# Attention's entry: other PSUM banks for the first scores, and the last norm's steps in other places

## The diff under test

The rings of PSUM banks for attention are no longer fixed numbers. They are set when attention's first matmuls are issued: the two banks of the masked convolution's last pair become the rings T (transposed probabilities) and pos (position taps), and the scores take four of the other six. The first values and queries use the scores' ring in place of o and pos. The last half's group means are issued right behind the first scores in place of w = 1. On VectorE the variance comes at the end of w = 0, the coefficient at w = 2, and the four normalisations at w = 3 to 6, one in each, in place of all at w = 2. No arithmetic is changed.

```diff
--- before.py
+++ after.py
@@ -646,8 +646,14 @@
 
 
 
-            ring.update(S=[0, 1, 2, 3], T=[4], M=[5], pos=[6], o=[7])
-            claimed.update(S=0, T=0, M=0, pos=0, o=0)
+            last_het = []
+
+            def rings3():
+
+                last_het[:] = [where[("het", CH - 1, b)] for b in range(2)]
+                others = [n for n in range(8) if n not in last_het]
+                ring.update(S=others[:4], M=others[4:5], o=others[5:], T=last_het[:1], pos=last_het[1:])
+                claimed.update(S=0, T=0, M=0, pos=0, o=0)
 
             def queries3(j, kind="M"):
                 pe.wait_ge(xn_ready[j // 2], 3 * NG + 2 * (j % 2) + 2)
@@ -752,8 +758,9 @@
                 mm(bank(n, 0, HW), wt("pW"), opp[:, t % 2, :], start=True, stop=True).then_inc(y3out_mm, 1)
 
             def start3():
-                keys_values3(0, "o")
-                queries3(0, "pos")
+                rings3()
+                keys_values3(0, "S")
+                queries3(0, "S")
 
             steps = {"norm": group_means, "ctx": context, "gate": gates, "taps": tap_sums, "conv": shift_taps,
                      "y1": y1, "y2": y2, "y3": y3, "mlp1": channel_mlp1,
@@ -765,6 +772,7 @@
                     steps[name](*at)
 
             scores3(0)
+            group_means(3, 1, "o")
             pe.wait_ge(diag_ready, 3)
             for w in range(NT + STEPS_MORE):
                 t, r = divmod(w, 4)
@@ -791,8 +799,6 @@
                     block3_v(2 * j + 1, "M")
                 if j < CH and 0 <= r8 - pos_step(j) < 5:
                     block3_pos(j, r8 - pos_step(j))
-                if w == 1:
-                    group_means(3, 1, "o")
 
 
         @block.vector
@@ -891,6 +897,15 @@
 
                     dve.wait_ge(y1out_mm, NP)
                     later_norm(3, g, lambda t: xn3[:, t, :])
+
+            def last_norm(w):
+
+                if w == 0:
+                    gn_variance(3, 1)
+                if w == 2:
+                    gn_coefs(3, 1)
+                if 3 <= w < 3 + NG:
+                    gn_apply(3, NG + w - 3, xn3[:, NG + w - 3, :])
 
 
             def apply2(g):
@@ -1262,8 +1277,7 @@
                     values_in(w - 1)
                 if r8 == 7 and j + 1 < CH:
                     values_in(2 * (j + 1))
-                if w == 2:
-                    norm(3, 1)
+                last_norm(w)
 
 
         @block.scalar
```

## What the kernel has to compute

```python
# block 4, area attention with 8 heads of 8 channels, 4 areas of 64 pixels for each image
q, k, v = conv1x1_bn(group_norm(x))          # one 1x1 convolution with a batch norm each
s = (q . k) * 8 ** -0.5                      # by head and area, 64 x 64
o = softmax(s) @ v
o = o + bn(depthwise_conv5x5(v))
x = x + bn(conv1x1(o))
```

## The kernel as it stood

| | before |
|---|---|
| time, median of 3 | 277.26 us (276.88 to 278.17) |
| span of the profiled execution | 276.1 us |
| TensorE matmuls busy | 219.0 us, 79% |
| VectorE busy | 189.2 us, 69% |
| ScalarE busy | 130.0 us, 47% |
| GpSimd busy | 35.3 us, 13% |
| matmuls, of 2424 | 512 of them L735 (probabilities x values), 20.5 us |
| largest on VectorE | L1199 22.0 us and L1192 21.9 us, 32 each |

### Its profile

The page is one execution under the profiler, slowest core; times in us unless marked ns, Lnnn a source line. Parts: engine busy times, 40 slices in busy tenths (PEclk is TensorE's granted clock), DMA queues, the critical chain, the costliest instruction groups (busy, mean ns, idle before and its releaser), DMA issues. The chain is left out here.

```text
span 276.1 us, 6285 instructions
## 1 busy us (share of the span) xinstructions
PE 219.0 (79%) x2424; PEld 138.4 (50%) x2424; DVE 189.2 (69%) x521; ACT 130.0 (47%) x326; POOL 35.3 (13%) x64
## 2 busy tenths in 40 slices
PE   0388898755599869988739995699889959998963
PEld 0246674424375646677516753345544634464641
DVE  2563433457689599198994866774868597779892
ACT  1025268822254467899700232466457355633510
POOL 1832000000100100000012440490020010000000
PEclk9997899997599999999977999789979999999985
DMA  6910000000000000000000005344024005400011
GB/s 226 419 45 2 1 0 4 0 0 2 0 0 0 4 0 0 2 1 5 1 0 2 2 2 119 71 102 93 5 71 110 15 0 118 113 22 23 2 28 48
DMA packets 8237, 11.46 MB, mean 42 GB/s; under 512 B 1552, under 2 KB 7824, under 8 KB 7952
## 3 DMA queue, kind: packets, MB, share of 16 engines
q1 hardware_dynamic: 8208, 11.07, 14.1%
HBM read 4.77 MB, written 1.05 MB: 21 GB/s over the span
## 5 line engine op out<-in xcount | busy, mean ns | idle before, releaser
L1456 ACT ACTIVATE region<-psum 128x512 f32<-128x512 f32 x32 | 19.0, 594 | 23.9 <-PE psum L717 23.6
L1192 DVE TENSOR_REDUCE smax<-psum 128x8 f32<-128x512 f32 x32 | 21.9, 684 | 11.2 <-PE psum L707 11.1
L1450 ACT ACTIVATE region<-region 128x512 f32<-128x512 f32 x32 | 20.1, 628 | 19.4 <-DVE region L1199 19.4
L1508 POOL TENSOR_TENSOR small<-small 128x4 f32<-128x4 f32 x8 | 8.1, 1018 | 150.6 <-DVE small L837 150.6
L717 PEld LDWEIGHTS psum<-const,region 128*128 128x128 f32 x128 | 14.3, 145 | 19.4 <-issue 10.2
L689 PE MATMUL psum<-region,w 128*32 128x512 f32 x160 | 23.0, 648 | 1.1 <-ACT v_pad L1435 1.0
L1199 DVE TENSOR_TENSOR region<-psum,smax 128x512 f32<-128x512 f32 x32 | 22.0, 688 | 0.6
L717 PE MATMUL psum<-const,region 128*128 128x128 f32 x128 | 21.1, 289 | 1.5 <-ACT region L1456 1.5
L735 PE MATMUL psum<-region 128*64 128x18 f32 x512 | 20.5, 214 | 0.0
L735 PEld LDWEIGHTS psum<-region 128*64 128x64 f32 x512 | 17.4, 137 | 5.2 <-issue 5.2
L641 PE MATMUL psum<-xn_pad,weight 64*64 64x256 f32 x288 | 17.9, 385 | 0.0
(11 more groups left out here) (171 smaller groups left out, 468.6 us busy)
## 6 DMA issues: line engine op xcount, KB each, us to landing
region<-v_pad SPq DMA_DIRECT2D x64, 80.0 KB, 2.1
weight<-weight_in SPq DMA_DIRECT2D x1, 1568.0 KB, 10.9
const<-const_in SPq DMA_DIRECT2D x1, 1042.0 KB, 7.6
X<-x SPq DMA_DIRECT2D x4, 256.0 KB, 4.4
out<-xn_pad SPq DMA_DIRECT2D x16, 64.0 KB, 2.0
weight<-weight_in SPq DMA_DIRECT2D x1, 918.0 KB, 5.1
const<-const_in SPq DMA_DIRECT2D x1, 64.0 KB, 3.3
param<-param_in SPq DMA_DIRECT2D x1, 43.0 KB, 2.5
```

The source lines that it names most:

```text
L1192: v.tensor_reduce(smax[:, w, :], src, X_AXIS, ALU.max).then_inc(smax_ready, 1)
L1450: a.activation(e3[:, u % NE, :], s_sub[:, u % NE, :], ACT.Exp, scale=HD ** -0.5).then_inc(e3_ready, 1)
L1456: a.activation(e3T[:, u % NE, :], bank(where[("e3T", u)]), ACT.Copy).then_inc(e3T_ready, 1)
```

## Expected

Around attention's entry the prediction took the masked convolution's end, VectorE, then TensorE as bounds. It summed 0.2 us (copies), 0.0 us (spreading) and some 0.3 us (clock) to about 0.5 us: 276.8 us, range 275.0 to 278.0 us.

## On the chip

Run time went down by 1.2%.

The changed kernel takes 273.89 us (median of 4 runs, 273.36 to 274.46) beside 277.40 us before (4 runs, 276.88 to 278.17): a ratio of 0.9876, with a 95% interval of 0.984 to 0.9912. The two profiled executions have spans of 276.1 and 271.8 us. Of these 4.3 us, 1.1 us are there before the change acts: the first taps of the convolution's last pair started at 161.30 us before and at 160.17 us after, through code that is the same. A second execution of the kernel before had it at 160.27 us.

The account below looks back on a forecast made before the run.

Parts of the forecast that it names:

- VectorE takes up the scores only some 0.8 us sooner: Attention's entry: VectorE's last statistics run until 169.25 us, so its first softmax starts about 0.8 us sooner, not 1.2 us.
- moving the variance ahead leaves only 0.2 us: Before the second softmax step: variance instructions (about 0.55 us) go first, so value copies freeing TensorE's bank come 0.2 us sooner.
- the relief of VectorE by the spreading ends in a wait for TensorE: Between third and fourth softmax steps: the 3.6 us taken off VectorE end in a wait for TensorE, gaining 0.0 us.
- the term for TensorE's clock: TensorE's slow clock, about 176 to 181 us: a chance that it falls on less work, counted as some 0.3 us.
- that the stretch begins earlier and covers the scores too: Strongest way to slower: scores take 2.2 us, not 1.12; some 1.5 us more, 278.8 us; slower by over 0.5%: 0.10.
- that it shrinks: Alternative outside the sum: TensorE's slow stretch at the entry shrinks instead, and some 2 us would be won.
- faster by over 0.5%: The whole kernel gets more than 0.5% faster: chance 0.29, beside 0.61 for within 0.5%.
- TensorE's own work sets the time behind the entry: Behind the entry TensorE is the limit: in 184 to 192 us it is busy for 8.00 of 8.00 us.

## Afterwards

### Why the prediction was wrong

The forecast was 276.8 us, about 0.5 us faster; measured were 273.89 us, 3.5 us faster.

The main cause of the outcome is the one wait of 1.22 us that the new banks take away: TensorE no longer waits for ScalarE to read out the convolution's last pair before it makes attention's first scores. With that wait alone put back into the changed kernel it took 277.78 us, 1.0011 of before; with only the banks changed, and the norm as before, it took 274.58 us, 0.9892; with only the norm's steps in their new places 278.52 us, 1.0012. Counted from the start of the convolution's last pair, the first scores start 1.28 us sooner (at 7.53 and 6.25 us). From there to the end the changed kernel's trace is 3.19 us shorter, so the earlier start is less than half of it. The rest lies in half-clock stretches, stretches in which TensorE's granted clock is 0.50 (1.2 GHz) in place of 1.00 (2.4 GHz). The points below tell it, by traces of single executions; times at which work starts are counted from the same place.

- Foreseen was that VectorE takes up the scores only some 0.8 us sooner, since its statistics come first: right (8.76 and 7.87 us, 0.89).
- Foreseen was that moving the variance ahead leaves only 0.2 us when the value copies free TensorE's bank: the mechanism is right, the size too small. The keys of the second pair started 0.45 us sooner; with the banks alone, where the variance is not ahead, 0.91 us.
- Foreseen was that the relief of VectorE by the spreading ends in a wait for TensorE, 0.0 us: nearly right. VectorE waited 3.56 us for the second tile's scores, and the spread norm without the banks won nothing. With the banks TensorE would wait 0.62 us for the norm, which the spreading saves, and 0.35 us are given back since GpSimd, held up by the spread normalisations, copies the next values late. The forecast had left GpSimd out.
- The step that failed is the term for TensorE's clock, "some 0.3 us as a chance that the slow stretch falls on less work". By the traces the half-clock stretches are worth most of 3.08 us (1.51 and 1.57 us, in this point and the next). The prediction took the stretch as bound to the work (keys and values, a transpose, position taps). It is not: as long as before (6.8 us), it moved and lay from 170.8 to 177.6 us in place of 175.4 to 182.2 us, so more of it fell into the wait for the value copies (5.21 us of TensorE's work in it, 6.16 before), and position taps and the second tile's scores ran at 1.20 and 1.12 us, in place of 1.94 and 1.70 us. From the keys to the transpose of the third softmax step after them (step 2) this and the end of the wait for VectorE's norm gave 1.51 us. The prediction had named both outcomes beside its sum: that the stretch begins earlier and covers the scores too (278.8 us), and that it shrinks (some 2 us won). It did begin earlier, but ended at 177.6 us, ahead of the scores at 178.45 us, and what came is near the second, which the 0.29 for "faster by over 0.5%" allowed for.
- A whole term was missing: before, the granted clock was 0.50 again from 202.7 to 206.1 us, some 30 us behind the entry, where the code is the same in both kernels. After, it was 1.00 in 200 to 208 us, and 1.57 us were won there. The rows that the prediction shows end at 192 us; the window of 192 to 208 us had 0.89. Filling TensorE's idle time ahead of this stretch in the kernel before took the stretch away, and the kernel took 276.23 us, 0.9956, or 1.2 us less, without any of the change. But in the one trace of it another stretch, at 225 us, cost the 1.58 us again, so the 1.2 us can't be put down to the second stretch alone.
- Foreseen was that TensorE's own work sets the time behind the entry (8.00 of 8.00 us busy from 184 to 192 us): it held, but for the second stretch and the 0.35 us for GpSimd. From the fifth tile's scores to the end, both kernels took 58.77 us.

The Trainium skill, page "TensorE: Matmul & The Clock Gate", section "What's actually happening", says that the gate is set by how busy TensorE has been recently, and that its observation does not restart with a kernel. The traces agree with the first: the first stretch follows a wait of 3.2 us, and went away when that wait was filled (1.00 from 168 to 180 us). With the second they are in keeping, no more: the same code, with the wait put back, gave a second stretch in one execution and none in another.

What stays open: what decides whether the second stretch comes. It came in both profiled executions of the kernel before and in one of two with the wait put back; with the norm's new places alone it came at 224 us. No wait above 0.98 us stood ahead of it, and the same wait stood there after the change without it. The mean granted clock, which was 0.933 or more in 3 of 4 runs of the changed kernel and in 1 of 51 of the kernel before, fits a stretch that is regular before and rare after, but doesn't say where in the kernel it lay. A trace says that it is worth 1.57 us, but since stretches moved rather than went when idle time was filled (to 180, 219 and 225 us), that its absence made this part of the gain is the best reading of single traces and not shown. The execution with the wait put back that had no second stretch took 0.65 us longer than the changed kernel, from the start of the last pair to the end, so the start alone explains a part of the 3.5 us only.

### What to carry to other kernels

Before giving a wait on a busy engine the price of its idle time, look at the granted clock in all windows behind it: here a release of 1.28 us was worth 3.5 us, by single traces because a half-clock stretch behind it hit less work and another one did not come. Banks or buffers that the stage before still reads should go to what is needed last: here two that ScalarE still read were moved from the first scores to the first transposes, 6.6 us later. A single trace can mislead by a stretch either way; take several executions before a gain is put down to one. When idle time is filled as an experiment, check that the filling fits: here 4.46 us in a wait of 3.19 us held up what came behind it by 0.97 us.

### What the runs showed of the hardware

Filling idle time on TensorE with matmuls that nothing reads keeps the clock at 2.4 GHz there (in the kernel before 1.00 in place of 0.92 from 172 to 176 us and of 0.50 from 176 to 180 us), but the kernel gained little: in the kernel before 0.9958, for it waited for VectorE next and the clock fell behind that wait (0.57 in 180 to 184 us); in the changed kernel nothing that can be resolved (0.9863 beside 0.9876), with a new stretch at 218 to 232 us (0.76). A wait of TensorE of 1.9 us, right behind work at full clock, was followed by a half-clock stretch just as the one of 3.2 us was. And a stretch came at 202.7 us of the kernel before with no wait above 0.98 us ahead of it from 184 us on.
